# Reordering the prologue of the first attention: statistics of a tile ahead of the copies of the previous one, bias tables on GpSimd, second half's layernorm on ScalarE

## The diff under test

VectorE takes the moments of the second batch half after the four rotation tables, and only the moments: the normalisation of that half goes to ScalarE as `x * rstd + (-mean * rstd)`, with the shift `lnm` made on VectorE and GpSimd. GpSimd makes both bias tables, the key table between the first and the second tile's power. The copies of the second half's `xnT` move into ScalarE's step 1 and those of the bias tables into its step 2. In VectorE's prologue steps, `turned` of the previous tile runs in the step after, behind the moments of the next tile and before `rotated`; the last tile's `turned` closes the prologue. TensorE gets one wait more ahead of the projection of tile 4.

```diff
--- before.py
+++ after.py
@@ -121,6 +121,7 @@
         kT = sb("kT", [P, 2, S], F32, in_a)
         vA = sb("vA", [P, 2, ST, HD], F32, in_a)
         gate = sb("gate", [P, 2, S], F32, in_a)
+        lnm = sb("lnm", [P, 2, ST], F32, in_a)
         pT = sb("pT", [P, WIDE], F32, in_a)
         probs = sb("probs", [P, WIDE], F32, in_a)
 
@@ -235,12 +236,13 @@
         ln_aggr = sem("ln_aggr")
         ln_var = sem("ln_var")
         ln_rstd = sem("ln_rstd")
+        ln_negated = sem("ln_negated")
+        ln_shift = sem("ln_shift")
         xn_ready = sem("xn_ready")
         xn_turned = sem("xn_turned")
         xnT_ready = sem("xnT_ready")
         tab_step = sem("tab_step")
         tab_made = sem("tab_made")
-        key_step = sem("key_step")
         tab_turned = sem("tab_turned")
         tab_ready = sem("tab_ready")
         q_mm = sem("q_mm")
@@ -472,10 +474,19 @@
                 at = slice(b * ST, (b + 1) * ST)
                 pool.tensor_tensor(ln_rs[:, at], ln_ve[:, at], half[:, at], ALU.pow).then_inc(ln_rstd, 1)
 
-            for b in range(B):
-                ln_power(0, b)
+            def bias_table(c):
+
+                for i, half_table in enumerate((cosf, sinf)):
+                    pool.tensor_tensor(halves(bias_part[c][i]), halves(half_table[:]), over_tiles(nvec[:, 2 * c + 1], i == 1), ALU.mult).then_inc(bias_step, 1)
+                pool.wait_ge(bias_step, 2 * c + 2)
+                pool.tensor_tensor(bias_part[c][0], bias_part[c][0], bias_part[c][1], ALU.add).then_inc(tab_step, 1)
+
+            ln_power(0, 0)
 
             def step(s, r, i=None):
+                if r == 1:
+
+                    bias_table(1)
                 if r < TILES:
 
                     pool.wait_ge(st_done, 2 * (s + 1))
@@ -486,11 +497,11 @@
                     pool.tensor_tensor(hnm[:], hneg[:], hrs[:], ALU.mult).then_inc(head_rs, 1)
 
             pool.wait_ge(scaled, 1)
-            for c, (half_table, v) in enumerate(((cosf, nvec[:, 1]), (sinf, nvec[:, 1]))):
-                pool.tensor_tensor(halves(bias_part[0][c]), halves(half_table[:]), over_tiles(v, c == 1), ALU.mult).then_inc(bias_step, 1)
-            pool.wait_ge(bias_step, 2)
-            pool.tensor_tensor(bias_part[0][0], bias_part[0][0], bias_part[0][1], ALU.add).then_inc(tab_step, 1)
-            pool.wait_ge(tab_made, 4)
+            bias_table(0)
+            ln_power(0, 1)
+            pool.wait_ge(ln_rstd, 2)
+            pool.wait_ge(ln_negated, 1)
+            pool.tensor_tensor(lnm[:, 1], lnm[:, 0], ln_rs[:, ST:], ALU.mult).then_inc(ln_shift, 1)
             steps(pool, step)
 
             def small_heads():
@@ -607,7 +618,11 @@
                     nc.scalar.copy(xnT[:, :, c * 2 * P:(c + 1) * 2 * P].rearrange("p k (n q) -> p n k q", n=2),
                                    ps[:, TURN_AT[r] + c, :].rearrange("p (n k q) -> p n k q", n=2, k=KT)).then_inc(xnT_ready, 1)
 
-            xnT_copies(0)
+            xnT_copies(0, (0, 1))
+            act.wait_ge(ln_shift, 1)
+            for n in range(ST, NT):
+                nc.scalar.activation(xn[:, n], x[:, n], ACT.Identity, bias=lnm[:, 1, n - ST:n - ST + 1],
+                                     scale=ln_rs[:, n:n + 1]).then_inc(xn_ready, 1)
 
             def step(s, r, i=None):
                 if 1 <= r <= TILES:
@@ -646,6 +661,8 @@
                     nc.scalar.copy(vA[:, ((r - 1) // ST) % 2, (r - 1) % ST],
                                    ps[:, first_bank(r - 1) + 1, KC:2 * KC]).then_inc(v_done, 1)
                 if r == 1:
+                    xnT_copies(0, (2, 3))
+                if r == 2:
 
                     for c in range(2):
                         act.wait_ge(tab_turned, c + 1)
@@ -807,31 +824,26 @@
                 if n == NT - 2 or n == NT - 1:
                     ln_apply(r, n - (NT - 2))
 
-            for b in range(B):
-                dve.wait_ge(ld_x[b], 16)
-                for n in range(b * ST, (b + 1) * ST):
-                    ln_tile(0, n)
-                ln_moments(0, b)
-                if b == 0:
-                    ln_apply(0, 0)
-
-
-
-                    dve.wait_ge(ld_const, 3 * 16)
-                    dve.tensor_scalar(nvec[:, 0:2], nvec[:, 0:2], HD ** -0.5, None, ALU.mult).then_inc(scaled, 1)
-            ln_apply(0, 1)
+            dve.wait_ge(ld_x[0], 16)
+            for n in range(ST):
+                ln_tile(0, n)
+            ln_moments(0, 0)
+            ln_apply(0, 0)
+
+
+
+            dve.wait_ge(ld_const, 3 * 16)
+            dve.tensor_scalar(nvec[:, 0:2], nvec[:, 0:2], HD ** -0.5, None, ALU.mult).then_inc(scaled, 1)
             dve.wait_ge(scaled, 1)
             for c in range(2):
                 dve.tensor_tensor(halves(rotA[:, c]), halves(cosf[:]), over_tiles(nvec[:, 2 * c]), ALU.mult).then_inc(tab_made, 1)
                 dve.tensor_tensor(halves(rotB[:, c]), halves(sinf[:]), over_tiles(nvec[:, 2 * c], True), ALU.mult).then_inc(tab_made, 1)
 
-            def key_bias():
-
-                for c, table in enumerate((cosf, sinf)):
-                    dve.tensor_tensor(halves(bias_part[1][c]), halves(table[:]), over_tiles(nvec[:, 3], c == 1), ALU.mult).then_inc(key_step, 1)
-                dve.wait_ge(key_step, 2)
-                dve.tensor_tensor(bias_part[1][0], bias_part[1][0], bias_part[1][1], ALU.add).then_inc(tab_step, 1)
-                dve.wait_ge(tab_made, 4)
+            dve.wait_ge(ld_x[1], 16)
+            for n in range(ST, NT):
+                ln_tile(0, n)
+            ln_moments(0, 1)
+            dve.tensor_scalar(lnm[:, 0], ln_mv[:, ST:, 0], -1.0, None, ALU.mult).then_inc(ln_negated, 1)
 
             def add_output(n):
 
@@ -842,7 +854,7 @@
             def step(s, r, i=None):
                 J = REP + 1
 
-                def rotated():
+                def rotated(s=s, r=r):
 
                     n = (r - 1) % ST
                     dve.wait_ge(norm_done, s * J)
@@ -863,7 +875,7 @@
                     dve.wait_ge(rotB_done, s * 2)
                     dve.tensor_tensor(mb[:], ma[:], mb[:], ALU.add).then_inc(rope_done, 1)
 
-                def query_moments():
+                def query_moments(s=s, r=r):
 
                     dve.wait_ge(q_mm, s + 1)
                     if r >= 1:
@@ -871,7 +883,7 @@
                     for h in range(REP):
                         dve.bn_stats(hst[:, h], ps[:, first_bank(r), h * HD:(h + 1) * HD]).then_inc(st_step, 1)
 
-                def turned():
+                def turned(s=s, r=r):
 
                     m = r - 1
                     st, n = (m // ST) % 2, m % ST
@@ -883,7 +895,7 @@
                     dve.tensor_tensor(qT[:, st, :, n * P:(n + 1) * P], ps[:, 3, :].rearrange("p (h q) -> p h q", h=REP),
                                       biasT[:, 0:1, n * P:(n + 1) * P].broadcast_to([P, REP, P]), ALU.add).then_inc(qkT_done, 1)
 
-                def key_moments():
+                def key_moments(s=s, r=r):
 
                     dve.wait_ge(kv_mm, s + 1)
                     dve.bn_stats(hst[:, REP], ps[:, first_bank(r) + 1, 0:HD]).then_inc(st_step, 1)
@@ -898,12 +910,15 @@
                     dve.tensor_scalar(hneg[:], hmv[:, :, 0], -1.0, None, ALU.mult).then_inc(st_done, 1)
 
                 if r < LAG:
+                    if r == 1:
+                        dve.wait_ge(tab_made, 4)
                     query_moments()
                     key_moments()
-                    if r == 1:
-                        key_bias()
+                    if r >= 2:
+                        turned(s - 1, r - 1)
                     if r >= 1:
                         rotated()
+                    if r == LAG - 1:
                         turned()
                 if LAG <= r < LAST - 1:
                     kp = (r - LAG) % 2
@@ -1329,6 +1344,8 @@
                 if r < LAG:
 
                     for tile in (0, 1) if r == 0 else (r + 1,) if r + 1 < LAG else ():
+                        if tile == LAG - 1:
+                            pe.wait_ge(xnT_ready, NT // 2)
                         project_queries(tile, tile)
                         project_keys(tile, tile)
                     if r == 0:
```

## The computation

```python
# x: (2, 512, 256)
x = x + attn_a(layernorm(x), w_qkv, w_o, q_norm_w, q_norm_b, k_norm_w, k_norm_b)
x = x + ffn(layernorm(x), ...)
x = x + attn_b(layernorm(x), ...)
x = x + ffn(layernorm(x), ...)

def attn_a(x, ...):                     # H 16, KV 4, D 128
    q, gate, k, v = split(x @ w_qkv.T)
    q = layernorm_per_head(q) * q_norm_w + q_norm_b
    k = layernorm_per_head(k) * k_norm_w + k_norm_b
    q, k = rope(q), rope(k)
    p = softmax(causal(q @ k.T / sqrt(128)))
    return ((p @ v) * sigmoid(gate)) @ w_o.T
```

## Where the time went without the edit

| what | value |
|---|---|
| time, median of 3 | 807.6 us |
| the profiled execution's own time | 801.39 us |
| its span | 799.4 us |
| TensorE busy | 702.5 us (88%) |
| VectorE busy | 540.1 us (68%) |
| ScalarE busy | 320.8 us (40%) |
| GpSimd busy | 186.5 us (23%) |
| mean granted clock | 0.944 |

### Its profile

The page is one execution under the profiler, slowest core; times in us unless marked ns, Lnnn a source line. Parts: engine busy times, 40 slices in busy tenths (PEclk is TensorE's granted clock), DMA queues, the critical chain, the costliest instruction groups (busy, mean ns, idle before and its releaser), DMA issues.

```text
span 799.4 us, 11759 instructions
## 1 busy us (share of the span) xinstructions
PE 702.5 (88%) x3903; PEld 437.4 (55%) x3920; DVE 540.1 (68%) x1873; ACT 320.8 (40%) x872; POOL 186.5 (23%) x256
## 2 busy tenths in 40 slices
PE   5559999999999999989999889975788988799993
PEld 3235566556565665556778544463445555554452
DVE  5768888888888888873411456566588884373738
ACT  1234555555555555553300234101467655224400
POOL 3221011111110111100000137502365632106710
PEclk9669999999999999999999989996899999986997
DMA  8600100010000000000019913440000000602345
GB/s 293 230 1 1 40 0 2 27 40 1 1 26 2 1 0 28 1 0 1 1 52 423 349 57 101 135 137 19 0 2 2 1 2 1 263 0 74 107 138 158
DMA packets 25147, 54.31 MB, mean 68 GB/s; under 512 B 3072, under 2 KB 20352, under 8 KB 24576
## 3 DMA queue, kind: packets, MB, share of 16 engines
q1 hardware_dynamic: 21728, 44.53, 15.7%
q0 software_dynamic: 3360, 9.05, 3.5%
HBM read 45.90 MB, written 11.53 MB: 72 GB/s over the span
## 4 chain that ended last, share of the span: by engine, by line
PE 40%; DVE 31%; ACT 17%; POOL 6%; issue 5%; DMA 1%; SPq 0%; ACTq 0%; POOLq 0%; DVEq 0%
PE ps L1255 7%; ACT probs L637 7%; ACT nq L621 6%; POOL hrs L484 4%; DVE ps L780 4%; DVE probs L927 4%; PE ps L1557 3%; DVE hst L872 3%; DVE x_res L1198 3%; PE ps L1627 3%; PE ps L1599 2%; PE ps L1464 2%; DVE qT L883 2%; PE ps L1614 2%; DVE oT L937 2%
## 5 line engine op out<-in xcount | busy, mean ns | idle before, releaser
L780 DVE CUSTOM_DVE_ANT_0 ps<-ps,maskb 128x512 f32<-128x512 f32 (+3 forms) x256 | 119.5, 520 | 62.4 <-PE ps L1276 47.2
L1241 PE MATMUL ps<-w_qkv_a,xnT 128*128 128x512 f32 (+1 forms) x256 | 99.9, 520 | 10.2 <-ACT nq L621 9.5
L484 POOL TENSOR_TENSOR hrs<-hve,half 128x5 f32<-128x5 f32 x32 | 38.5, 1203 | 277.4 <-DVE hneg L898 275.4
L621 ACT ACTIVATE nq<-ps,hnm,hrs 128x128 f32<-128x128 f32 x160 | 59.2, 459 | 71.0 <-POOL hnm L486 71.0
L656 ACT COPY pT<-ps 128x512 f32<-128x512 f32 (+1 forms) x96 | 43.2, 523 | 106.6 <-PE ps L1356 106.6
L1276 PE MATMUL ps<-kT,qT 128*128 128x512 f32 (+3 forms) x256 | 76.6, 443 | 1.0 <-DVE qT L883 1.0
L1288 PE MATMUL ps<-pT,vA 128*128 128x512 f32 (+3 forms) x256 | 74.2, 433 | 0.0
L637 ACT ACTIVATE probs<-ps,negmax 128x512 f32<-128x512 f32 (+3 forms) x128 | 66.5, 557 | 9.4 <-DVE negmax L780 8.8
L1276 PEld LDWEIGHTS ps<-kT,qT 128*128 128x128 f32 x256 | 44.5, 195 | 40.9 <-issue 25.6
L1241 PEld LDWEIGHTS ps<-w_qkv_a,xnT 128*128 128x128 f32 x256 | 47.6, 204 | 34.7 <-issue 21.2
L1288 PEld LDWEIGHTS ps<-pT,vA 128*128 128x128 f32 x256 | 48.6, 190 | 27.1 <-issue 15.3
(11 more groups left out here) (179 smaller groups left out, 1287.9 us busy)
## 6 DMA issues: line engine op xcount, KB each, us to landing
w_down<-in_w_down SPq DMA_DIRECT2D x2, 4096.0 KB, 13.2
rows<-pair_rows SPq DMA_DIRECT2D x16, 512.0 KB, 4.6
pair_rows<-in_zeros SPq DMA_DIRECT2D x4, 1024.0 KB, 12.4
w_qkv_a<-in_w_qkv SPq DMA_DIRECT2D x4, 768.0 KB, 5.7
w_gate<-in_w_gate SPq DMA_DIRECT2D x4, 512.0 KB, 3.3
w_o<-in_w_o SPq DMA_DIRECT2D x1, 2048.0 KB, 16.2
xn_rows<-xn SPq DMA_DIRECT2D x2, 1024.0 KB, 9.8
x_res<-in_x SPq DMA_DIRECT2D x2, 512.0 KB, 6.0
```

The source lines that it names most:

```text
L484: pool.tensor_tensor(hrs[:], hve[:], half[:, 0:REP + 1], ALU.pow).then_inc(head_pow, 1)
L621: nc.scalar.activation(nq[:, h], src, ACT.Identity, bias=hnm[:, h:h + 1], scale=hrs[:, h:h + 1]).then_inc(norm_done, 1)
L780: return dve.tensor_tensor_reduce(out=scores, in0=scores, in1=maskb[:, S - (i4 + 1) * P:], scale=-1.0, scalar=HUGE, op0=ALU.add, op1=ALU.m ...
L1241: mm = pe.matmul(dst, xnT[:, k, col:col + P], w, start=(k == 0), stop=(k == KT - 1))
```

## Forecast, written ahead of the run

Up to the first scores no engine is full; a serial chain through VectorE, GpSimd, ScalarE and TensorE bounds the start. 7.5 + 2.7 us, less 1 for buffers, gives 9.2 off 807.6: 798.4 us, range 794.0 to 802.5.

## Measured

Change in run time: -1.5%.

The kernel after took 794.76 us (median of 4 runs, 793.67 to 794.94) against 806.5 us before, a ratio of 0.9851 with a 95% interval of 0.9829 to 0.9873. A second set of four runs gave 795.28 us (794.73 to 796.31) beside 807.22 us for the kernel before, ratio 0.987 (0.9806 to 0.9934). The profiled execution took 793.67 us, its span is 791.5 us.

The account below looks back on a forecast made before the run.

Parts of the forecast that it names:

- less 1: In the prologue, 1 us taken off the gain for buffers that bind instead: one `nq`, GpSimd ahead of the moments.
- The first tile's moments on VectorE at about 16 us: In the prologue, tables made earlier and normalisation on ScalarE bring these moments from 21.95 to about 16 us: 6 us.
- The second tile's scaling 7.5 us earlier, and all that follows with it: In the prologue, ScalarE's second scaling starts near 27 instead of 34.59 us, with the key table as longer arm: 7.5 us.
- Two later waits of VectorE for the transposes, 1.34 us each, gone: In later prologue steps, two of VectorE's waits for the turning go and the last stays: 2.7 us.
- The rest unshortened: After the first scores, near 46.5 us, everything follows unshortened; attention's steady part is not touched.
- The rival for a slower time: In the prologue, GpSimd's key table slowed to 11.8 us, other operations losing some 4; time near 810.5 us; chance of slower 0.03.

## Looking back

### Why the prediction was right, with the wrong parts in its sum

The forecast was 798.4 us with a range of 794.0 to 802.5, 9.2 us faster, all of it from an earlier start of the first attention's scores. Measured were 794.76 us, 11.7 us faster: the direction and the range held, at the low end of the range. By two profiles of each kernel the parts were these. A tile's copies are VectorE's additions that write its turned queries and keys to `qT` and `kT`; a tile's scaling is ScalarE's `nq`.

| stretch | before | after | gain | forecast |
|---|---|---|---|---|
| start to the first tile's copies | 34.7, 34.3 us | 31.1, 31.7 us | 3.1 us | 7.5 us (taken at the second scaling) |
| first copies to first scores | 20.9, 19.6 us | 15.8, 16.1 us | 4.3 us | 2.7 us, less 1 |
| first mixture layer, from its router to the second attention | 100.2, 105.7 us | 105.8, 104.6 us | -2.2 us | nothing |
| second mixture layer, router to the end | 103.1, 103.1 us | 98.0, 98.0 us | 5.1 us | nothing |

The main cause of the measured outcome is the earlier start of the scores, 54.8 to 47.4 us in the mean of the two profiles, 7.4 us; more than half of it comes from taking the next tile's moments ahead of the copies. The second part is the 5.1 us of the last mixture layer, which the change does not touch. The second profiles of the two kernels close the sum: first scores 6.1 us earlier, and 5.1 us in the last layer, of 11.0 us of span (805.3 to 794.3). The first profiles do not: 8.7 and 5.1 us stand against 7.9 us of span, because that execution of the kernel before was a quick one, with 100.2 us in the first mixture layer where the other three took 104.6 to 105.8. Nearly all timed executions of the kernel before took over 804 us, so its second profile stands for them.

That the scores, forecast near 46.5 us, came at 46.96 and 47.79 is in part luck: the first row was forecast 4.4 us too large and the second 1.6 to 2.6 us too small. And the time lies 3.6 us under the forecast, though the scores started no earlier than forecast: 1.1 us of that is the kernel before, which measured 806.5 and not 807.6 us, and the rest comes from stages that the forecast held unchanged.

**The first tile's moments on VectorE at about 16 us.** They came at 18.6 and 19.2. The four rotation tables ran beside GpSimd's own table and took 0.69 us once and then 1.75 us each; alone they had taken 0.68, so this cost 3.2 us. I had priced the contention, from the normalisation that took 4.29 instead of 1.38 us beside GpSimd, only in the rival, and had left it out of the sum, though the change puts four two-input operations of VectorE beside three of GpSimd. The Trainium skill, in "SBUF — State Buffer", section "SBUF: two separate sides", says that a VectorE operation with both inputs in SBUF and a GpSimd operation that reads SBUF exclude each other for a whole instruction; the trace agrees, with starts 1.7 to 1.8 us apart on both engines, in turn.

**The second tile's scaling 7.5 us earlier, and all that follows with it.** It started 5.5 to 6.5 us earlier, near 28 us, and that failed to matter: VectorE's next action in its list is the first tile's copies, and these wait for the bias tables, which TensorE turns only behind the third tile's projection (4.49 and 5.49 us, mostly or wholly at the lower clock, where 2.85 us were taken at the full one) and ScalarE copies behind the second scaling. Only 3.1 us were left there. With the keys' bias table moved back from GpSimd to VectorE, the second scaling came another 1.2 us earlier, at 26.93 us, and the first copies came at 31.05 us, where they had come at 31.12 and 31.74. This is the step that failed: I measured the gain at an event that another arm overtook.

**Two later waits of VectorE for the transposes, 1.34 us each, gone.** The mechanism was right and the term too small. With nothing changed but that a tile's copies come behind the next tile's moments (the deferral), the first copies came at 33.44 us and the first scores 16.4 us behind them, instead of 19.6 to 20.9; with the whole change but the deferral it was 21.0, and with the whole change 15.8 and 16.1. So the deferral is worth 3.2 us (19.6 less 16.4) to 5.2 us (21.0 less 15.8), where 2.7 less 1 had been forecast; some 1.5 us of the larger figure are one projection at the lower clock. Two waits did go: they had been 0.86 us each in the second profile before and 1.74 and 1.34 in the first, the 1.74 behind a projection of 4.54 instead of 2.85 us and the 1.34 by transposes of 1.04 instead of 0.66 us, both at the lower clock. What I left out is the third tile's moments, 1.8 us: before, they came behind the first tile's copies; now they fill the time in which those copies wait for the bias tables. The timeline of the kernel before (second profile), then of the kernel after:

```profile
34.32 0.29 DVE L881 TENSOR_TENSOR kT<-ps,biasT 128x128 f32<-128x128 f32 x1 [4.09 <-ACT biasT L652]
...
35.13 0.88 DVE L872 BATCH_NORM_STATS2 hst<-ps 128x6 f32<-128x128 f32 x4
...
36.93 0.68 DVE L853 TENSOR_TENSOR mb<-nq,rotB 128x512 f32<-128x512 f32 x1
```

```profile
27.92 0.88 DVE L884 BATCH_NORM_STATS2 hst<-ps 128x6 f32<-128x128 f32 x4
...
31.92 0.68 DVE L865 TENSOR_TENSOR mb<-nq,rotB 128x512 f32<-128x512 f32 x1
```

VectorE's idle time ahead of the first copies fell from 4.09 to 1.30 us. The two waits and the moments make 0.86 + 0.86 + 1.8 = 3.5 us in one profile and 1.74 + 1.34 + 1.8 = 4.9 us in the other, where 3.5 (19.6 to 16.1) and 5.1 us (20.9 to 15.8) were measured.

**The rest unshortened.** It held for the attention (from first scores to the last output projection 387.4 and 389.1 us before, 387.5 and 388.8 after) and failed for the second mixture layer. Its windows right behind the router, of the kernel before and then of the kernel after, both in their second profile:

```profile
702.30:711.00 8.70, 8.70 (x37) 6.32 (x38) 3.80 (x27) 1.63 (x2) 0.00 (x0) 0.65 0.25 83
```

```profile
696.30:705.00 8.70, 8.65 (x44) 5.96 (x45) 4.69 (x27) 2.48 (x3) 0.00 (x0) 1.00 0.27 88
```

The granted clock is the third number from the end: 0.65 against 1.00 of full speed, so partly at 1.2 GHz in one and all at 2.4 GHz in the other. The router's matmuls took 4.76 against 3.79 us, and the layer ended 5.1 us sooner, counted from its router. In both, TensorE had worked in short bursts with waits of 0.7 to 2.5 us just before.

Why the later stages keep the clock in the kernel after is open. It isn't settled by the start in microseconds: at 696.4 us the stretch ran at the lower clock in one execution of the kernel before and at full clock in one of the kernel after. Nor does it go with when the scores start: with the deferral alone they started at 49.84 us and the layer took 103.1 us (granted clock 0.86), with the whole change but the deferral they started at 52.45 us and it took 98.0 us (0.92). The timed runs point the same way: 802.71 and 800.78 us, where by the scores alone the first would be the faster, though their intervals overlap. So the 5.1 us go with the other half of the change, the reordered tables and layernorm, by one profile of each half; by what way is open. With 8.5 us of additions on VectorE put before the scores of the kernel after, the scores started 6.4 to 7.2 us later, the layer took 101.4 us and the time was 8.9 to 9.5 us longer. So what happens before the scores reaches that layer; that stretch also left TensorE idle, and does not tell a late start from the history of the clock.

**The rival for a slower time**, contention tripling the key table and other operations, to 810.5 us, did not come: beside VectorE GpSimd's table operations took 1.27 to 1.77 us instead of 1.27, a factor of 1.4 at the most.

### What to carry to other kernels

In a pipeline's prologue, let the engine for which the others wait do first what it can do at once, and only then what waits for another engine's reply; here that exchange of two calls gave 3.2 to 5.2 us in four steps, while moving a 2 us table to another engine moved neither the time nor the first scores by more than 0.8 us. When a change makes an event earlier, look for the next place where its engine waits for another arm, and take the gain there. A gain of one per cent needs more than one profile of each kernel: the clock in stages that the change does not touch was worth 5 us, once against the gain (first mixture layer, first profiles) and once for it (second mixture layer).

### What the runs showed of the hardware

- The same matmuls of one layer took 86.6 us or 81.2 us of TensorE's time, by the granted clock, and the layer 103.1 or 98.0 us. In the first mixture layer the kernel before, in two executions whose routers started 0.1 us apart, was granted 1.00 and 0.55 over the same 10 us. The Trainium skill, in "TensorE: Matmul & The Clock Gate", section "What's actually happening", says that the gate's monitor runs free of the kernel's start, so that the point of transition varies; those two executions are in line with it, and no run here shows the monitor itself.
- Two-input fp32 operations of 128x512 on VectorE took 0.69 us alone and 1.75 us beside a like one on GpSimd, which took 1.59 to 1.77 instead of 1.27 us. Normalising four tiles took VectorE 1.38 us alone and 4.29 us beside GpSimd's table, and ScalarE 2.08 us.
